# Expert tiles in two classes, part of the final layer norm inside the expert stage

### What is the reference?

```python
x = x + gnn(layernorm(x), src, dst, edge_weight, W, bias)
t = layernorm(x)
logits = t @ gate_w + gate_b
topk_vals, topk_idx = top_k(logits, 2)
topk_w = softmax(topk_vals)
h = relu(einsum('bsh,ehf->bsef', t, w1) + b1)          # 256 -> 512, 16 experts
expert_out = einsum('bsef,efh->bseh', h, w2) + b2      # 512 -> 256
y = t + sum(topk_w * take(expert_out, topk_idx))
out = x + (y - mean(y)) / sqrt(var(y) + 1e-5) * gamma + beta
```

### Which lines change?

Rows of the first 13 pairs of `ORDER` (the node tiles 0 to 11 and 36 to 48) form a first class. The steps of the expert stage take first the tiles of every expert that hold rows of this class, then the rest of every expert; there are still 113 steps. After step 65 both results of these nodes are written. From step 75 on, one group of 4 node tiles is handled in every 6 steps, 6 groups in all: SyncE loads both results, VectorE adds them and does the statistics, ScalarE applies scale and shift, VectorE multiplies by gamma and adds `G`, ScalarE issues the store. The final stage keeps 25 tiles in 7 groups (2, 4, 1, 6, 6, 4, 2), and there too scale and shift go to ScalarE, and gamma and `G` are applied to a whole group at a time. At the end of the router the last placement stands before the count, and some loads, register reads and blank tails stand in another order.

```diff
+EARLY = 13
+EARLY_TILES = [v for a in ORDER[:EARLY] for v in windows_of(a)]
+LOW_END = max(v for v in EARLY_TILES if v < W // 2) + 1
+HIGH_START = min(v for v in EARLY_TILES if v > W // 2)
+assert sorted(EARLY_TILES) == list(range(LOW_END)) + list(range(HIGH_START, W))
+EARLY_TOKENS = sum(LASTR if v == W - 1 else P for v in EARLY_TILES)
+EARLY_STEPS = (2 * EARLY_TOKENS + X * (P - 1) + X) // P
+EG = 4
+EGS = [(i, EG) for i in range(0, LOW_END, EG)] + [(i, EG) for i in range(HIGH_START, W - 1, EG)]
+NEG = len(EGS)
+assert LOW_END % EG == 0 and (W - 1 - HIGH_START) % EG == 0 and NEG % 2 == 0
+PACE = 6
+EG0 = EARLY_STEPS + 10
+assert EG0 - 1 - XR >= EARLY_STEPS and EG0 + PACE * NEG < STEPS
+
+SIZES = [2, 4, 6, 6, 4, 2]
+FGS = [(LOW_END + sum(SIZES[:k]), n) for k, n in enumerate(SIZES)]
 FGS.insert(2, (W - 1, 1))
-assert sum(SIZES) == W - 1
+assert LOW_END + sum(SIZES) == HIGH_START and max(n for i, n in FGS) <= FG
...
+def early_turn(s):
+
+    g, k = divmod(s - EG0, PACE)
+    return (g, k) if 0 <= g <= NEG else (-1, -1)
...
-            for e in (0, 1, 4, 5, 8, 9):
+            for e in (0, 1, 4, 5):
                 blank_tail(sp, e)
+
+            def slot_and_expert(s):
+                return sp.value_load(step_row[0:1, s:s + 1], min_val=0, max_val=NSLOT - P), expert_of(sp, s)
+
             sp.wait_ge(steps_ready, 1)
+            first_step = slot_and_expert(0)
             sp.wait_ge(spare_blank, 16)
             for b in range(3):
                 sp.wait_ge(tok_scattered[b], 16 * sum(2 * tok_shape(i)[1] for i in range(b, PAIRS, 3)))
             for s in range(STEPS):
                 if s % TG == 0 and s < X:
                     sp.wait_ge(tails_blank[s // TG], 16 * TG)
-                if s == 3:
-                    for e in (12, 13):
+                if s in (4, 6):
+                    for e in (2 * s, 2 * s + 1):
                         blank_tail(sp, e)
-                at = sp.value_load(step_row[0:1, s:s + 1], min_val=0, max_val=NSLOT - P)
-                e = expert_of(sp, s)
+                at, e = slot_and_expert(s) if s else first_step
                 x8 = s % XR
                 wait(sp, y_out[s % 4], 16 * ((s - XR) // 4 + 1))
                 sp.dma_start(xs[x8], slot_in[bass.ds(at, P), :]).then_inc(xs_in[x8], 16)
                 sp.dma_start(b2_r[x8], b2[bass.ds(e, 1), :].partition_broadcast(P)).then_inc(b2_in[x8], 16)
+                if s == 1:
+                    load_w1(sp, s, e)
                 if s >= 4:
                     sp.wait_ge(up_done, s - 3)
                     load_w1(sp, s, e)
+                g, k = early_turn(s + 1)
+                if k == 0 and g < NEG:
+                    if g == 0:
+                        for u in range(4):
+                            sp.wait_ge(y_out[u], 16 * len(range(u, EARLY_STEPS, 4)))
+                    wait(sp, early_summed, g - 1)
+                    wait(sp, early_stored[g % 2], 16 * (g // 2))
+                    for k, y in enumerate((e_a, e_b)):
+                        by_row = moe_out[k * NP:(k + 1) * NP, :].rearrange("(p w) d -> p w d", w=W)
+                        sp.dma_start(y[g % 2], by_row[:, EGS[g][0]:EGS[g][0] + EG, :]).then_inc(early_in[g % 2], 16)
...
+                if i == PAIRS:
+                    tok_keep_turned(i - 1)
                 if i >= 2:
                     tok_raise(i - 2)
...
-                if 1 <= i <= PAIRS:
+                if 1 <= i < PAIRS:
                     tok_keep_turned(i - 1)
...
-            for s in range(2):
-                load_w1(act, s, expert_of(act, s))
-            for e in (10, 11):
-                blank_tail(act, e)
+            load_w1(act, 0, expert_of(act, 0))
             keep_xs(0)
             act.wait_ge(xs_in[1], 16)
-            for s in range(2, 4):
-                load_w1(act, s, expert_of(act, s))
+            load_w1(act, 2, expert_of(act, 2))
             keep_h(0)
+            load_w1(act, 3, expert_of(act, 3))
             keep_xs(1)
-            for e in (14, 15):
-                blank_tail(act, e)
             for s in range(STEPS):
                 if s + 1 < STEPS:
                     keep_h(s + 1)
                 if s + 2 < STEPS:
                     keep_xs(s + 2)
-
-
-            for g, (i, n) in enumerate(FGS):
+                if s in (0, 1):
+                    for e in (10 + 4 * s, 11 + 4 * s):
+                        blank_tail(act, e)
+                g, k = early_turn(s)
+                if k == 0 and g > 0:
+                    act.wait_ge(out_ready, g)
+                    act.dma_start(rows_of(out, EGS[g - 1][0], EG), e_a[(g - 1) % 2]).then_inc(early_stored[(g - 1) % 2], 16)
+                if k == 2:
+                    act.wait_ge(var_known, g + 1)
+                    act.activation(tok_small[g % 2][:, 1, 0:EG], tok_small[g % 2][:, 0, 0:EG], ACT.Sqrt).then_inc(sd_known, 1)
+                if k == 3:
+                    act.wait_ge(mix_scaled, g + 1)
+                    for m in range(EG):
+                        last = act.activation(e_a[g % 2][:, m, :], e_a[g % 2][:, m, :], ACT.Identity, scale=tok_small[g % 2][:, 4, m:m + 1],
+                                              bias=tok_small[g % 2][:, 5, m:m + 1])
+                    last.then_inc(mix_used, 1)
...
+            for g, (i, n) in enumerate(FGS):
+                r = LASTR if i == W - 1 else P
+                small_ = tok_small[g % 2]
+                act.wait_ge(var_known, NEG + g + 1)
+                act.activation(small_[0:r, 1, 0:n], small_[0:r, 0, 0:n], ACT.Sqrt).then_inc(sd_known, 1)
+                act.wait_ge(mix_scaled, NEG + g + 1)
+                for m in range(n):
+                    last = act.activation(z_t[g % 2][0:r, m, :], mix_at(g, m, r), ACT.Identity, scale=small_[0:r, 4, m:m + 1],
+                                          bias=small_[0:r, 5, m:m + 1])
+                last.then_inc(mix_used, 1)
+                if g > 0:
+                    mix_store(g - 1)
+            mix_store(len(FGS) - 1)
...
+            tok_place(PAIRS - 1)
             dve.wait_ge(counted, 2)
             dve.tensor_tensor(fill_row, row_bank[1][0:1, 3 * P:3 * P + X], slot_base[0:1, :], ALU.add)
             dve.drain()
             dve.memset(done[:], 0.0).then_inc(tails_known, 1)
-            tiles_of(tiles_T[:, :], row_bank[1][0:X, 0:P]).then_inc(tiles_ready, 1)
-            tok_place(PAIRS - 1)
+            tiles_of(tiles_T[:, :], row_bank[1][0:X2, 0:P]).then_inc(tiles_ready, 1)
...
+            def early_sum(g):
+                dve.drain()
+                dve.wait_ge(early_in[g % 2], 32 * (g // 2 + 1))
+                dve.tensor_tensor(e_a[g % 2], e_a[g % 2], e_b[g % 2], ALU.add).then_inc(early_summed, 1)
+
+            def early_measure(g):
+                mv = tok_mv[g % 2]
+                dve.drain()
+                for m in range(EG):
+                    dve.bn_stats(stats[:, m, :], e_a[g % 2][:, m, :])
+                dve.drain()
+                for m in range(EG):
+                    dve.bn_aggr(mv[:, m, :], stats[:, m, :])
+                dve.drain()
+                wait(dve, mix_used, g - 1)
+                dve.tensor_scalar(tok_small[g % 2][:, 0, 0:EG], mv[:, 0:EG, 1], EPS, None, ALU.add).then_inc(var_known, 1)
+
+            def early_scale(g):
+                dve.wait_ge(sd_known, g + 1)
+                dve.reciprocal(tok_small[g % 2][:, 2, 0:EG], tok_small[g % 2][:, 1, 0:EG])
+                refine(tok_small[g % 2], P, 0, EG)
+                shift(tok_small[g % 2], tok_mv[g % 2], P, 0, EG).then_inc(mix_scaled, 1)
+
+            def early_times(g):
+                dve.wait_ge(mix_used, g + 1)
+                dve.tensor_tensor(e_a[g % 2], e_a[g % 2], over(gamma_sb, 0, [[0, EG], [1, D]]), ALU.mult)
+
+            def early_add(g):
+                dve.drain()
+                dve.tensor_tensor(e_a[g % 2], e_a[g % 2], G[:, EGS[g][0]:EGS[g][0] + EG, :], ALU.add).then_inc(out_ready, 1)
...
+                g, k = early_turn(s)
+                if 0 <= g < NEG:
+                    if k == 0:
+                        early_sum(g)
+                    elif k == 1:
+                        early_measure(g)
+                    elif k == 2:
+                        early_scale(g)
+                    elif k == 4:
+                        early_times(g)
+                    elif k == 5:
+                        early_add(g)
...
-                for m in range(n):
-                    last = dve.scalar_tensor_tensor(out=z_t[g % 2][0:r, m, :], in0=mix_at(g, m, r), scalar=mv[0:r, m, 0:1],
-                                                    in1=gamma_sb[0:r, :], op0=ALU.subtract, op1=ALU.mult)
-                    if m == n - 1:
-                        last.then_inc(mix_used, 1)
-                    if steps:
-                        dve.drain()
-                        steps.pop(0)()
-                for step in steps:
-                    dve.drain()
-                    step()
-                dve.drain()
```

(144 more changed lines are left out.)

### What did one profiled run look like?

One profiled execution on the slowest core, in us unless ns is written; L12 is line 12 of the kernel. 1 busy time (PEld: TensorE's weight loads), 2 busy tenths in 40 slices (PEclk: granted clock), 3 DMA queues, 4 the chain that ended last, 5 costly groups with the idle time before them and its releaser, 6 DMA issues.

```text
span 3013.0 us, 36134 instructions
## 1 busy us (share of the span) xinstructions
PE 2750.1 (91%) x11084; PEld 1927.2 (64%) x11084; DVE 1290.1 (43%) x3136; ACT 370.6 (12%) x977; POOL 1761.7 (58%) x1835
## 2 busy tenths in 40 slices
PE   2899678788999999999999999999999979999986
PEld 1477555556655665566555554544688868999974
DVE  6567533454445544343444333300243333333338
ACT  2510000000000000000000000000253323333320
POOL 5777777777777777777777777772032232332220
PEclk9999888899999999999999999999999989999997
DMA  9688646646566565656555653223665538888765
GB/s 290 147 289 294 221 156 197 199 156 200 169 203 202 177 213 171 208 173 192 182 165 179 193 183 87 87 65 93 200 201 171 167 125 252 249 247 247 248 214 180
DMA packets 486444, 571.86 MB, mean 190 GB/s; under 512 B 92407, under 2 KB 391037, under 8 KB 485966
## 3 DMA queue, kind: packets, MB, share of 16 engines
q1 hardware_dynamic: 232770, 366.54, 38.6%
q10 hardware_dynamic: 191388, 174.34, 17.9%
q0 software_dynamic: 62096, 28.66, 3.8%
HBM read 372.95 MB, written 200.56 MB: 190 GB/s over the span
## 4 chain that ended last, share of the span: by engine, by line
PE 88%; issue 4%; DVE 4%; DMA 1%; DVEq 1%; ACTq 1%; SPq 0%; ACT 0%; POOL 0%; POOLq 0%
PE row L1314 35%; PE row L1317 18%; PE col L1327 9%; PE col L1340 9%; PE row L1420 7%; PE col L1429 6%; PE row L1277 2%; PE eq L1411 1%; PE row L1369 1%; ACTq L713 1%; DMA adj<-zeros 1%; DVE room L1255 0%; DVEq L1247 0%; DVE room L1054 0%; DVE stats L1228 0%
## 5 line engine op out<-in xcount | busy, mean ns | idle before, releaser
L678 POOL DMA_INDIRECT adj<-tot_all,idx_all x1612 | 1544.3, 958 | 512.3 <-issue 491.2
L1314 PE MATMUL row<-room 128*128 128x512 f32 x2352 | 1051.5, 608 | 109.4 <-issue 108.8
L1314 PEld LDWEIGHTS row<-room 128*128 128x128 f32 x2352 | 457.7, 196 | 678.2 <-issue 676.2
L1317 PE MATMUL row<-room 128*128 128x256 f32 x2450 | 539.9, 381 | 4.8 <-DMA room<-adj 4.8
L1317 PEld LDWEIGHTS row<-room 128*128 128x128 f32 x2450 | 467.6, 191 | 90.2 <-issue 28.6
L1054 DVE TENSOR_TENSOR room<-row,room 128x256 f32<-128x256 f32 x49 | 20.8, 425 | 964.0 <-PE row L1317 964.0
L694 POOL DMA_INDIRECT moe_out<-room x113 | 120.5, 1067 | 317.7 <-DVE room L1213 313.6
L688 POOL DMA_INDIRECT slot_in<-room,pos_t x98 | 95.4, 974 | 325.4 <-DVE pos_t L1152 303.2
L1340 PE MATMUL col<-room 128*128 128x256 f32 x1254 | 282.2, 382 | 0.7 <-DVE room L1054 0.7
L1327 PE MATMUL col<-room 128*128 128x256 f32 x1196 | 266.8, 381 | 15.8 <-DVE room L1054 15.8
L1064 DVE TENSOR_TENSOR G<-col,G 128x512 f32<-128x512 f32 x234 | 161.6, 691 | 269.6 <-PE col L1340 136.4
(11 more groups left out here) (180 smaller groups left out, 1625.6 us busy)
## 6 DMA issues: line engine op xcount, KB each, us to landing
room<-adj SPq DMA_DIRECT2D x422, 448.0 KB, 4.5
adj<-zeros ACTq DMA_DIRECT2D x45, 3136.0 KB, 13.6
room<-in_L_ffn_w SPq DMA_DIRECT2D x109, 512.0 KB, 4.4
adj<-tot_all,idx_all POOLq DMA_INDIRECT x1612
room<-adj SPq DMA_DIRECT2D x159, 128.0 KB, 3.3
room<-adj SPq DMA_DIRECT2D x45, 384.0 KB, 3.6
room<-slot_in SPq DMA_DIRECT2D x113, 129.0 KB, 3.6
room<-in_L_ffn_b SPq DMA_DIRECT2D x113, 128.0 KB, 4.2
```

The costliest lines, as they stand in the source:

```text
L678: pool.indirect_dma_start(adj[:, :], bass.IndirectOffsetOnAxis(ap=idx_all[:, col:col + 1], axis=0), tot_all[:, col:col + 1], None).then_in ...
L1314: last = pe.matmul(row_bank[w % 2][:, :].rearrange("p (h d) -> p h d", h=2), block_, yz(s), start=(s == 0), stop=(s == W - 1))
L1317: last = pe.matmul(row_bank[w % 2][:, D:2 * D], block_, yz(s)[:, 1, :], start=(s == 0), stop=(s == W - 1))
```

### How long did it take before?

| | |
|---|---|
| time, median of 3 | 3020.85 us (3016.16 to 3021.58) |
| profiled execution, its time / its span | 3014.82 us / 3013.0 us |
| TensorE busy, granted clock over the span | 2750.1 us (91%), 0.964 |
| VectorE, ScalarE, GpSimd busy | 1290.1, 370.6, 1761.7 us |
| last column sum ends / first multiplication of the expert stage | 2455.9 us / 2494.51 us |
| last multiplication of the expert stage / end of span | 2914.2 us / 3013.0 us |

### What was predicted before the run?

TensorE was taken to bound the expert stage, VectorE the last stage. 3020.85 - 36.4 (groups) - 4 (router's end) + 4 (stalls) = 2984.5 us; predicted 2984 us, 8 times in 10 between 2973 and 3000.

### What happened to the run time?

Change in run time: -1.2%.

The changed kernel takes 2983.04 us (median of 4, 2980.69 to 2984.95); the kernel before, measured beside it, 3019.85 us (median of 4, 3016.16 to 3021.58). The ratio is 0.9883, with a 95% interval of 0.987 to 0.9896: 36.8 us less by the medians. The two profiled executions have spans of 2981.2 and 3013.0 us, 31.8 us apart.

What follows compares the result with a forecast made beforehand.

Steps and rivals of the forecast that it cites:

- Four groups of six leave the end at 9.11 us each, 36.4 us: Last stage: 24 of 49 node tiles leave, exactly four groups of six at 9.11 us each, so 36.4 us leave the path.
- The new order inside a group gains about 1 us, given back in the last group: Last stage: two whole-group operations cost about 3.5 us, near twelve smaller ones; 1 us off, given back through ScalarE.
- The earlier placement and register reads at the router's end take 4 us off: Router's end: last placement moves ahead of the tile count; with earlier register reads, 4 us off the gap.
- VectorE fits into the steps: Expert stage: each group adds at most some 2.6 us to VectorE in one 3.73 us step it uses for a third.
- The transfers nearly fill the DMA engines, 4 us of stalls: Expert stage: 6 groups add 9.4 MB in about 134 us, queued in front of weight loads; 4 us of stalls added.
- the added-up 248 + 70 GB/s against 365: Expert stage: 70 GB/s added to 248 at share 0.81, where 365 GB/s filled the DMA engines; just under full.
- The way to the other side: Expert stage: full DMA engines delay weights in 36 steps, TensorE pauses, clock falls; 47 us, so 3028 us; slower 0.03.
- The price of 47 us: Expert stage: cost if full DMA engines delay the weight loads, 36 steps at 1.3 us each.

### Why was the prediction right?

The kernel was forecast at 2984 us and measured at 2983.04 us. **The main cause of the gain is that 24 of the 49 node tiles left the final stage, where every microsecond is on the path, for steps of the expert stage where VectorE, ScalarE and the DMA engines had room beside TensorE.** With only these tiles put back into the final stage the kernel took 3009.95 us, 26.9 us more, and the final stage 95.8 us instead of 62.1.

- *Four groups of six leave the end at 9.11 us each, 36.4 us.* The final stage went from 97.4 to 62.1 us, 35.3 less. The size was right because VectorE set the pace of the old stage (busy 33.6 of the 36.5 us that four groups of six took), so that groups could be subtracted as whole periods.
- *The new order inside a group gains about 1 us, given back in the last group.* That the net is about nothing held in the kernel as measured, but both sizes were off. The prediction put two operations over six tiles, 3.5 us, near what twelve smaller ones had taken. The two did take 3.5 us, but the twelve had taken 5.3. So the gain per group is larger than counted: with all 49 tiles in the new order, groups of six stood 8.0 us apart instead of 9.12. The loss is larger too and lies at the start of the stage, not in the last group: 21.7 us from the first statistics to those of the first group of six, against 18.0 before. TensorE can't fill a part of PSUM again until ScalarE has read it; it idled 5.13 us before the first group of six until ScalarE was done, and VectorE then waited 4.69 us for TensorE. This hand-over alone does not explain the loss: in two other kernels with the same final order the stretch took 17.9 and 18.0 us, at a granted clock of 0.80 and 0.79 instead of 0.71, and the final stage 58.2 and 58.4 us. With the old order put back and all else kept, the kernel took 2981.83 us and the final stage the same 62.1 us: slower groups, but a start of 18.9 us. So nothing was gained by the new order for 25 tiles in that comparison, and how much it gives depends on TensorE's clock at the start, whose cause stays open.
- *The earlier placement and register reads at the router's end take 4 us off.* From the last column multiplication to the first up multiplication it went from 33.5 to 28.9 us, 4.6 less: 2.95 us because the last scatter is issued earlier, 1.9 because the first row load follows it sooner, 0.2 given back behind it. With the old order put back this stretch took 34.2 us. The whole time then was 2985.07 us, only 2.0 more, which the spread of the runs (3 to 4 us) does not tell from nothing or from 4.
- *VectorE fits into the steps.* It did: busy 62% at most, and TensorE lost 0.83 us in 135.
- *The transfers nearly fill the DMA engines, 4 us of stalls.* This term was too large. The expert stage got 2.0 us longer, and 1.6 us of that went away when the early groups were taken out (one profiled execution each). TensorE waited only 0.3 us for transfers beside the early groups. The engines were at 0.91 while moving 285 to 309 GB/s, not just under full, as the added-up 248 + 70 GB/s against 365 had suggested.
- *The way to the other side was DMA engines so full that the weights come late, TensorE pauses and its clock falls.* It exists, at a distance, and without the clock. With 1.97 MB more in every early group the engines were full, the expert stage 15.4 us longer and the kernel at 2994.81 us; with 2.1 MB more and each extra load waiting in SyncE's queue for the one before, it was 35.0 us longer and the kernel at 3016.7 us, nearly the whole gain lost. TensorE was idle 17% of the time there and still had a granted clock of 1.00. The price of 47 us was not reached even with the early groups' loads of 1.05 MB tripled.

That the forecast met the median to 1 us is in part luck. The three stages together got 37.9 us shorter in the traces where 36.4 were forecast, and the final stage of the same code measured between 58.2 and 62.1 us in different profiled executions.

What stays open besides is the spread ahead of the change: the last column multiplication began at 2455.5 us in the profiled execution before and at 2461.6 after, and between 2455.1 and 2463.1 in five variants that differ only later. It can account for the two spans differing by 31.8 us where the medians differ by 36.8, and it limits what the times alone can say about parts worth 2 us.

### What carries over to other kernels?

If a last stage is bound by an engine that idles in the stage before, the thing to move is whole groups, and the gain is the groups times their period in the chain; what is needed is an order of the earlier work that finishes some of the inputs soon enough. Check the room by engine in the receiving stage, DMA share and GB/s included, and keep waits for the moved work out of the queue that feeds the critical engine: when about 2 MB per group were added here, such waits cost more (about 20 us, an estimate) than the bytes did (about 15). A faster order inside a group is worth little when the group count is small and the start of the stage gets slower by it. Compare the granted clock of a short stage before reading a few microseconds in it: the same code took 58 us in some executions and 62 in others.

### What did the runs show of the hardware that I had not expected?

GpSimd's scatters of results became slower beside the early groups, although no instruction of theirs changed: mean 963 ns between 2780 and 2910 us before, 1323 ns after (same stretch, same instruction). With the early groups taken out it was 963 ns again. The long ones are those that start while VectorE runs an operation of 1024 elements with two inputs in SBUF. Here are the early sum with a scatter (1.87 us against 0.95 for one without), the statistics with their scatter one step later, and a scatter that started 0.17 us ahead of the sum and stayed at 0.95 us:

```profile
2781.77 1.22 DVE L1296 TENSOR_TENSOR room<-room 128x1024 f32<-128x1024 f32 x1
2781.95 1.87 POOL L747 DMA_INDIRECT moe_out<-room  x1 [2.78 <-DVE room L1334]
...
2785.50 1.41 DVE L1302 BATCH_NORM_STATS2 stats<-room 128x6 f32<-128x256 f32 x4
...
2785.68 0.95 POOL L747 DMA_INDIRECT moe_out<-room  x1 [1.86 <-DVE room L1334]
...
2827.07 0.95 POOL L747 DMA_INDIRECT moe_out<-room  x1 [1.86 <-DVE room L1334]
...
2827.24 1.22 DVE L1296 TENSOR_TENSOR room<-room 128x1024 f32<-128x1024 f32 x1 [0.44 <-issue]
```

A longer operation delays the scatter by more. Beside VectorE's additions of 1792 elements, seven in the expert stage of either kernel, a scatter takes 2.67 us:

```profile
2527.75 2.02 DVE L1129 TENSOR_TENSOR G<-G,tot_all 128x1792 f32<-128x1792 f32 x1
...
2527.93 2.67 POOL L747 DMA_INDIRECT moe_out<-room  x1 [2.78 <-DVE room L1334]
```

In both cases the scatter ends 0.83 us after VectorE's operation. Full DMA engines are not the cause: between 2505 and 2530 us their share was 1.01, and the scatters beside no such operation took 0.95 us.

The Trainium skill, "VectorE: DVE Perf Modes", section "Two Vector instructions with no wait between them", names a second SBUF read interface that VectorE's second SBUF input uses and that is shared with GpSimd. The trace agrees in that the statistics, with one input, left the scatter at 0.95 us. No run here shows that this interface is the reason. It cost nothing in this kernel, since GpSimd waits for VectorE in every step, 1.86 us even after the scatter of 1.87 us.
